# High and low expert weights side by side: 256-column down products in a mixture-of-experts kernel, halves added by VectorE

## The edit

The high and low weights of each 128-row piece now lie side by side, 256 columns. For each piece, the high part of `h` is multiplied with all 256 columns in one matmul (high by high into result columns 0 to 127, high by low into columns 128 to 255), and the low part of `h` with the high 128 columns as before. The order is: wide and narrow of piece 0, the bias, then narrow and wide of pieces 1 to 3, so nine matmuls for a half instead of thirteen. `mix` runs twice for each half, once for each 128 columns of the result; the second waits for a semaphore that the first raises, and the second raises `y_done`.

```diff
-        W2h = flat[:, 4096:8192].bitcast(f16).rearrange("p (e r k d) -> p e r k d", e=NE, r=2, k=HC)
+        W2h = flat[:, 4096:8192].bitcast(f16).rearrange("p (e k r d) -> p e k r d", e=NE, r=2, k=HC)
...
-                        a = act.activation(W2h[:, e, 0, :, :], W2s[:, e, :, :], ACT.Copy, scale=SCALE)
+                        a = act.activation(W2h[:, e, :, 0, :], W2s[:, e, :, :], ACT.Copy, scale=SCALE)
...
-                i = dve.scalar_tensor_tensor(W2h[:, e, 1, :, :], W2s[:, e, :, :], SCALE, W2h[:, e, 0, :, :], ALU.mult, ALU.subtract)
+                i = dve.scalar_tensor_tensor(W2h[:, e, :, 1, :], W2s[:, e, :, :], SCALE, W2h[:, e, :, 0, :], ALU.mult, ALU.subtract)
...
-                dve.scalar_tensor_tensor(Rw[:, u, b, 0:D], ps[4 + b][:, 0:D], Rw[:, u, b, w:w + 1], Rw[:, u, b, 0:D],
-                                         ALU.mult, ALU.add).then_inc(y_done[b], 1)
+                for r in range(2):
+                    if r:
+                        dve.wait_ge(y_added[b], n + 1)
+                    i = dve.scalar_tensor_tensor(Rw[:, u, b, 0:D], ps[4 + b][:, r * D:(r + 1) * D], Rw[:, u, b, w:w + 1], Rw[:, u, b, 0:D],
+                                                 ALU.mult, ALU.add)
+                    i.then_inc((y_added, y_done)[r][b], 1)
...
-                o = ps[4 + b][:, 0:D]
-                w = lambda r, k: W2h[:, bass.ds(x_, 1), r, k, :].rearrange("p a d -> p (a d)")
+                o = ps[4 + b][:, 0:2 * D]
+                w = lambda k, r: W2h[:, bass.ds(x_, 1), k, 0:r, :].rearrange("p a r d -> p (a r d)")
                 hk = lambda r, k: Hp[:, hs, r, k * P:(k + 1) * P]
-                pe.matmul(o, allone[:, :], b23[:, bass.ds(x_ * D, D)], start=True, stop=False)
-                for k in range(HC):
-                    pe.matmul(o, hk(0, k), w(0, k), start=False, stop=False)
-                    pe.matmul(o, hk(1, k), w(0, k), start=False, stop=False)
-                    i = pe.matmul(o, hk(0, k), w(1, k), start=False, stop=(k == HC - 1))
+                pe.matmul(o, hk(0, 0), w(0, 2), start=True, stop=False)
+                pe.matmul(o[:, 0:D], hk(1, 0), w(0, 1), start=False, stop=False)
+                pe.matmul(o[:, 0:D], allone[:, :], b23[:, bass.ds(x_ * D, D)], start=False, stop=False)
+                for k in range(1, HC):
+                    pe.matmul(o[:, 0:D], hk(1, k), w(k, 1), start=False, stop=False)
+                    i = pe.matmul(o, hk(0, k), w(k, 2), start=False, stop=(k == HC - 1))
                 i.then_inc(y_psum[b], 1)
```

More of the change, by code:

```diff
@@ L281, in build @@
         fw_loaded = sem("fw_loaded")
-        h_psum, h_full, h_parts, y_psum, y_done = ([sem(f"{name}{b}") for b in range(HALVES)]
-                                                   for name in ("h_psum", "h_full", "h_parts", "y_psum", "y_done"))
+        h_psum, h_full, h_parts, y_psum, y_added, y_done = ([sem(f"{name}{b}") for b in range(HALVES)]
+                                                   for name in ("h_psum", "h_full", "h_parts", "y_psum", "y_added", "y_done"))
         r_loaded = [sem(f"r_loaded{u}") for u in range(RING)]
```

## The program it belongs to

```python
logits = xt @ Wr + br
probs = softmax(logits); top_p, top_idx = top_k(probs, 2)
weights = top_p / top_p.sum(-1)
xe = layernorm(xt) * ln_g[e] + ln_b[e]
h = gelu(xe @ W1[e] + b1[e])           # 128 -> 512
y = h @ W2[e] + b2[e]                  # 512 -> 128, the down product
out = (weights * y of the two chosen experts).sum
x = x + out
```

## The kernel as it stood

| | us |
|---|---|
| three runs | 1380.28, 1409.39, 1426.92 |
| their median | 1409.39 |
| the profiled execution's own time | 1378.97 |
| its span, first to last instruction | 1377.1 |
| FFN, first transpose to last | 637.1 to 1355.5 |

### Its profile

One profiled execution on the slowest core, in us unless ns is written; L12 is line 12 of the kernel. 1 busy time (PEld: TensorE's weight loads), 2 busy tenths in 40 slices (PEclk: granted clock), 3 DMA queues, 4 the chain that ended last, 5 costly groups with the idle time before them and its releaser, 6 DMA issues. The chain is left out here.

```text
span 1377.1 us, 32435 instructions
## 1 busy us (share of the span) xinstructions
PE 1159.9 (84%) x8886; PEld 876.7 (64%) x8887; DVE 649.1 (47%) x2170; ACT 550.9 (40%) x1217; POOL 556.5 (40%) x608
## 2 busy tenths in 40 slices
PE   3999897897867798454999999999969999999996
PEld 1555697565857476213777777777757777777775
DVE  5777301775301777542554555555434444444443
ACT  1566311452201443212444444444434444444443
POOL 2666201431431876773333333333323333333333
PEclk9999755555555555556999999999989999999998
DMA  7674102562002236121222222222122222222220
GB/s 191 199 224 135 54 0 75 154 198 62 29 29 67 74 117 200 56 93 57 80 73 76 75 72 75 74 78 74 61 76 75 75 70 79 72 76 74 76 76 26
DMA packets 120178, 121.54 MB, mean 88 GB/s; under 512 B 23703, under 2 KB 93486, under 8 KB 120123
## 3 DMA queue, kind: packets, MB, share of 16 engines
q1 hardware_dynamic: 100508, 77.86, 20.2%
q0 software_dynamic: 14816, 34.63, 7.3%
q10 hardware_dynamic: 4800, 8.39, 1.6%
HBM read 75.98 MB, written 46.04 MB: 89 GB/s over the span
## 5 line engine op out<-in xcount | busy, mean ns | idle before, releaser
L999 DVE TENSOR_TENSOR AB<-AB 128x512 f16<-128x512 f32 x268 | 185.7, 693 | 328.4 <-ACT AB L660 306.5
L657 ACT ACTIVATE AB<-ps 128x512 f16<-128x512 f32 x268 | 160.1, 597 | 248.2 <-PE ps L1172 245.6
L1187 PE MATMUL ps<-PPb,AB 128*128 x1072 | 251.6, 236 | 0.1
L1189 PE MATMUL ps<-PPb,AB 128*128 x1072 | 251.3, 235 | 0.0
L1170 PE MATMUL ps<-B,PPb 128*128 128x128 f16 x1072 | 250.5, 236 | 0.5
L1172 PE MATMUL ps<-B,PPb 128*128 128x128 f16 x1072 | 250.3, 236 | 0.0
L1188 PE MATMUL ps<-PPb,AB 128*128 x1072 | 243.8, 228 | 0.0
L1171 PE MATMUL ps<-B,PPb 128*128 128x128 f16 x1072 | 243.7, 230 | 0.0
L514 POOL DMA_INDIRECT row_dram<-B x134 | 131.5, 982 | 239.3 <-DVE B L1005 222.0
L514 POOL DMA_INDIRECT out<-B x134 | 131.3, 980 | 238.5 <-DVE B L1005 234.2
L660 ACT ACTIVATE AB<-ps 128x512 f32<-128x512 f32 x268 | 158.6, 592 | 0.0
(11 more groups left out here) (224 smaller groups left out, 1981.5 us busy)
## 6 DMA issues: line engine op xcount, KB each, us to landing
B<-row_dram SPq DMA_DIRECT2D x134, 132.0 KB
PPb<-in_L_conv_protein_pair SPq DMA_DIRECT2D x32, 512.0 KB, 4.7
B<-row_dram SPq DMA_DIRECT2D x134, 68.0 KB
rows<-in_x SPq DMA_DIRECT2D x32, 256.0 KB, 2.7
g_dram<-work ACTq DMA_DIRECT2D x32, 256.0 KB, 2.4
work<-g_dram SPq DMA_DIRECT2D x32, 256.0 KB
ABT<-in_x SPq DMA_DIRECT2D x32, 256.0 KB
row_dram<-B POOLq DMA_INDIRECT x134
```

Of the source, the lines that this page charges most:

```text
L657: act.activation(Hp[:, hs, 0, :], ps[HB[hs]][:, :], ACT.Gelu, scale=1.0 / SCALE)
L999: dve.tensor_tensor(Hp[:, hs, 1, :], Hf[:, b, :], Hp[:, hs, 0, :], ALU.subtract).then_inc(h_parts[b], 1)
L1187: pe.matmul(o, hk(0, k), w(0, k), start=False, stop=False)
L1189: i = pe.matmul(o, hk(0, k), w(1, k), start=False, stop=(k == HC - 1))
```

## Expected

The prediction took TensorE's instruction issue, in groups begun by register operations, to bound the kernel. Gain 125 - 3 - 1 = 121 us; 1379 - 121 = 1258, with 14.5 carried to the median: 1272 us, range 1240 to 1345.

## On the chip

New time over old: 0.9058, so faster.

The median of ten runs went from 1393.02 to 1260.90 us. The ratio is 0.9058, 95% interval 0.8998 to 0.9118: the kernel takes 9.4% less time. A ratio with an interval leaves out executions over 1.5% above the fastest of the same kernel, so it can differ from the ratio of the medians. The forecast was 1272 us, with a range of 1240 to 1345.

What follows compares the result with a forecast made beforehand.

Steps and rivals of the forecast that it cites:

- What bounds the kernel: In the FFN, TensorE itself makes the 4.96 us step; each group beginning with a register operation costs 0.12 to 0.13.
- rival 4: VectorE sets TensorE's step: the second addition adds 0.77 us to all 134 steps, 103 us, 1497 in all; chance 0.04.
- TensorE's issue: In a down half, four single-matmul groups go: 0.75 us instead of 1.23, 0.48 x 260 halves = 125 us gained.
- The deduction for the ends of the lists: At each end of the two lists a step or so waits for others, so 260 of 268 halves were counted.
- TensorE's columns: In down, 1664 columns stay; a pair needs 0.18 us; gain 73 us if the sequencer cannot run ahead.
- VectorE: In `mix`, 268 more additions, 0.38 us more per half, hidden except at each list's end: about 1 us cost.
- the cover: Slack between the end of `mix` and TensorE wanting its PSUM bank again: 2.9 us before, 1.5 after.
- Half clock: After each of about 22 turns the array falls 1.1 us behind instead of 0.5; 12 us uncovered, 3 taken.
- stores: Stores and reloads of buffers that `norm` needs: worst case 0.2 x 67 = 13 us, taken as 0.
- `W2h`: Writing the weights before the FFN: the same 8 and 8 instructions with the same elements, cost 0.
- The third rival: Denser stores and loads make first-list reloads 1 us longer than the 5.1 limit: 47 us lost, 1320; chance 0.07.
- The 15.9 us carried: Whole time: median of four executions above the profiled one, scaled by 1258/1379 to 14.5 us and added.

Runs made afterwards that it cites:

- third and fourth addition: The kernel after with a third addition in each `mix`: FFN 593.8 us; with four additions, each waiting for the one before: FFN 642.1 us.

## Afterwards

### Why the prediction was right, step by step

**What bounds the kernel.** Shown from both sides: register operations put back take all of the gain away (717.7), register operations taken away from before bring all of it (582.9). One reading of the prediction counts the same time twice: the 12.3 us of waiting for VectorE and the 11.2 us for nothing are the matmul's and the weight load's view of the same turns, as at this one before:

```profile
852.35 0.20 PEld L1147 LDWEIGHTS ps<-ident,B 128*128 128x128 f32 x2 [2.23 <-issue]
852.35 0.43 PE L1147 MATMUL ps<-ident,B 128*128 128x128 f32 x2 [2.10 <-DVE B L989]
```

All six waits for VectorE stand at turns, so in those 185 us no step between turns waited for VectorE, and rival 4 had even less for it than was said.

**TensorE's issue.** Predicted 0.75 us for a half, measured 0.75. The sum was mis-sized in two terms: 260 halves at 0.48, 125 us, where 268 at 0.50 were named as the bound, 134. The step fell by 4.96 - 3.95 = 1.01 us, 0.50 for a half, and without the second addition the FFN is 718.4 - 584.3 = 134.1 us shorter. The deduction for the ends of the lists does not show.

**TensorE's columns.** A wide matmul is two narrow ones, at either clock; matmuls of after from start to start, timeline (granted clock 0.54 from 773 to 776 us, 1.00 from 776 to 779):

```profile
773.35 0.31 PE L1193 MATMUL ps<-PPb,AB 128*128 x1
773.46 0.42 PE L1194 MATMUL ps<-PPb,AB 128*128 x1
773.67 0.31 PE L1193 MATMUL ps<-PPb,AB 128*128 x1
...
776.08 0.22 PE L1193 MATMUL ps<-PPb,AB 128*128 x1
776.13 0.27 PE L1194 MATMUL ps<-PPb,AB 128*128 x1
776.24 0.22 PE L1193 MATMUL ps<-PPb,AB 128*128 x1
```

The narrow one occupies 0.11 and 0.05, the wide one 0.21 and 0.11. A pair is 0.16 at the full clock, less than the 0.18 reckoned, and the sequencer did run ahead: with every pair at 0.16 the half would be 0.87 and the gain 0.36 x 260 = 94 us (73 by the prediction's 0.18).

**VectorE.** This step missed in part. About 1 us was predicted, at the ends of the lists only, and 4.6 was measured: the cover was not enough everywhere, and TensorE waited at eight places within the FFN. That most of the 103 us is hidden beside TensorE is shown. That it stays so until VectorE falls behind by more than a turn gives back fits the third and fourth addition in the first list, and not the fourth in the second.

**Half clock, stores, `W2h`.** The 3 us for the half-clock stretches were not measured alone, and no run shows what they cost. Reloads cost about what they did: over the FFN `norm` waited for them 4.5 us (2.8 before), and TensorE 9.9 us (9.4 before), all of it where the second list begins. The third rival's 47 us are not there. Writing `W2h` took the same 8 and 8 instructions, with medians of 616 and 672 ns (617 and 672 before).

The terms summed to 121 us; the FFN gave 129.5. The 134.1 of the kernel with one addition already has whatever the half clock costs in it, so 125 - 3 = 122 stands against 134.1, 12 too low, and 1 against 4.6, nearly 4 too low. That the errors offset each other in part is luck. The 15.9 us carried from the profiled execution to the median came out near the 14.0 of the ten runs (1393.02 - 1378.97). The whole, 1272 against 1260.9, is 11 us off, nearly all of it the gain.

### What to carry to other kernels

When matmuls take addresses from registers, look at the gaps from weight load to weight load by line: if they follow the register operations and not the columns, count groups that share one address, and lay the data so that more work follows each. Here, widening the matmuls brought nothing by itself; sharing their address did. Before moving work to another engine compare the two engines' steps, not their busy shares, and count what pauses such as the turn can give back: the same addition cost 5 us as the third, with VectorE's round hardly above TensorE's step, and 48 as the fourth.

### What the hardware showed that was not expected

The first stages, the same instructions in all nine profiles but for the layout of `W2h`, ended anywhere between 634.6 us (three additions) and 678.1 (one addition), and this is larger than most of the effects above. One part of it is seen in TensorE's float32 products there. Windows 50 to 100 us, first of before, then of after (columns as in Rows 2):

```profile
50.00:100.00 50.00, 50.00 (x212) 27.02 (x211) 39.14 (x173) 30.39 (x93) 31.32 (x60) 1.00 0.73 221
```

```profile
50.00:100.00 50.00, 50.00 (x118) 24.07 (x118) 22.30 (x99) 15.78 (x49) 18.63 (x33) 1.00 0.43 130
```

Groups by line, the same stretch, of before and of after:

```profile
L1035 PE MATMUL ps<-Wz,work 128*128 128x256 f32 x106 | 37.0, 431 | 0.0
```

```profile
L1039 PE MATMUL ps<-Wz,work 128*128 128x256 f32 x60 | 36.6, 714 | 0.0
```

The granted clock stands at 1.00 in both, TensorE has no idle time in both, and yet the same kind of matmul takes 714 ns instead of 431, and 118 matmuls start instead of 212. Both executions hold both paces: over the whole line the lengths go from 379 to 795 ns in each, and the slow stretch is longer in after's. The granted clock does not tell of this. Its cause was not tried.
